# A new slot table for attention, initial loads in another order, zero products, rotation from PSUM, and finer scan ticks

### Which function is being tuned?

```python
B, L, H = 8, 512, 128
D = GAMMA ** jnp.abs(n - m)
Q, K, V = xpos(X @ W_Q), xpos(X @ W_K, downscale=True), X @ W_V
p = softmax(einsum('bqd,bkd->bqk', Q, K)) * D
attn = einsum('bqk,bkv->bqv', p, V)
...
probs = softmax(xf @ router_w + router_b)      # 64 experts of width 32, top 8
tw, ti = top_k(probs, 8); tw = tw / sum(tw)
routed = sum over e of cw_e * (silu(xf @ W1 + B1) @ W2 + B2)   # cw_e: the token's weight of expert e
shared = sum of 2 MLPs (128 -> 256 -> 128, silu)
...
state = tanh(state * exp(A) + Bu_t)            # 512 steps, 32 states
y = states @ C_w.T + C_b + x @ D_w.T + D_b
...
x = x + attn(layernorm(x)); x = x + ffn(layernorm(x)); x = x + scan(layernorm(x)); x = x + ffn(layernorm(x))
```

### What does the change do?

- The slots of attention's stages and of the first block's preparation are other ones; the number of attention slots stays.
- The rotary and decay tables (1 MB and 0.45 MB) are loaded by SyncE's queue behind the first two and three batches of X, where ScalarE's queue loaded them from the start.
- Products of zeros (128x512, into bank 7, read by nobody) are issued: four at the start of PE's program, and one at each of four slots in and before the first batches of attention.
- VectorE's rotary product reads the projection's bank instead of ScalarE's copy, and it is now that product that frees the bank. `turned` and `rot` have two buffers.
- The scan gives 21 steps to 8 slots (before: 8 to 3), and inside layer norms, top-8 search, reciprocal and gate choice there are more places where a due step is issued. The reciprocal of 128x256 is cut in four.

Two tiles, `gate_hi` and `gate_lo`, also stand elsewhere in the list of SBUF tiles.

```diff
 ATTEND = {
-    "stats": -22, "aggregate": -22, "rstd": -23, "nmean": -19, "apply": -18, "transpose": -3, "x_turned": -5,
-    "q": -1, "k": 3, "values": -1, "copy_q": 3, "copy_k": 10, "copy_values": 8, "rotate_q": 7, "rotate_k": 11,
-    "turn_q": 10, "add_q": 10, "turn_k": 11, "add_k": 11, "split": 18, "split_low": 46, "score": (33, 33, 42, 45),
-    "maximum": (34, 35, 39, 40), "exp": (32, 33, 41, 44), "weights": (37, 44, 46, 48), "decay": (37, 39, 45, 47),
-    "out": (46, 47, 51, 51), "scale": 50, "x": 52,
+    "stats": -28, "aggregate": -27, "rstd": -32, "nmean": -19, "apply": -13, "transpose": 1, "x_turned": -4,
+    "q": 4, "k": 5, "values": 11, "copy_q": 3, "copy_k": 5, "copy_values": 11, "rotate_q": 7, "rotate_k": 8,
+    "turn_q": 1, "add_q": 5, "turn_k": 1, "add_k": 9, "split": 18, "split_low": 30, "score": (35, 35, 40, 43),
+    "maximum": (31, 33, 37, 39), "exp": (32, 33, 37, 44), "weights": (40, 40, 47, 49), "decay": (38, 38, 43, 44),
+    "out": (45, 49, 52, 52), "scale": 48, "x": 52,
...
-CONSTANTS, CONSTANTS_LOW = ATTEND_LAST + -85, ATTEND_LAST + -64
+IDLE_FIRST = 4
+IDLE_AT = {ATTEND_FIRST - 16: 1, ATTEND_FIRST + 7: 1, ATTEND_FIRST + 12: 1, ATTEND_FIRST + 35: 1}
+CONSTANTS, CONSTANTS_LOW = ATTEND_LAST + -69, ATTEND_LAST + -51
...
-STEPS_IN, SLOTS_IN = 8, 3
+STEPS_IN, SLOTS_IN = 21, 8
...
-    "stats": -59, "aggregate": -54, "normalise": -69, "transpose": -43, "turned": -46, "logits": -39,
-    "high": -49, "low": -13, "maxima": -42, "replace": -41, "below_max": -36, "tanh": -40, "reciprocal": -33,
-    "choose": -25, "scale": -22, "gateT": -19, "gate_copy": -23,
+    "stats": -56, "aggregate": -55, "normalise": -67, "transpose": -39, "turned": -38, "logits": -35,
+    "high": -46, "low": -17, "maxima": -38, "replace": -36, "below_max": -34, "tanh": -35, "reciprocal": -26,
+    "choose": -25, "scale": -22, "gateT": -17, "gate_copy": -24,
...
         raw = sb("raw", [P, 2, L], within=attn)
-        turned = sb("turned", [P, 2, L], within=attn)
-        rot = sb("rot", [P, 2, L], within=attn)
+        turned = sb("turned", [P, 2, 2, L], within=attn)
+        rot = sb("rot", [P, 2, 2, L], within=attn)
...
             load_x(1)
+            sp.dma_start(rope[:], ropes).then_inc(w_rope, 16)
             load_x(2)
+            sp.dma_start(dtab[:], Dtab).then_inc(w_decay, 16)
...
-                    sp.wait_ge(emptied[PROJECTED[i]], fills(PROJECTED[i], "attend", "qk"[i], b) + 1)
-                    if b > 0:
-                        sp.wait_ge(qk_ready, 2 * (b - 1) + i + 1)
+                    sp.wait_ge(raw_ready[i], b + 1)
+                    if b > 1:
+                        sp.wait_ge(qk_ready, 2 * (b - 2) + i + 1)
                     for half in range(2):
-                        sp.dma_start(turned[half * HALF:(half + 1) * HALF, i],
+                        sp.dma_start(turned[half * HALF:(half + 1) * HALF, b % 2, i],
...
         def _(pool):
+            nc.gpsimd.memset(p[:, 0], 0.0).then_inc(idle_ready, 1)
...
                     pool.wait_ge(w_rope, 16)
-                nc.gpsimd.tensor_tensor(turned[:, i], turned[:, i], rope[:, 2 * i + 1], ALU.mult).then_inc(turn_step, 1)
+                nc.gpsimd.tensor_tensor(turned[:, b % 2, i], turned[:, b % 2, i], rope[:, 2 * i + 1], ALU.mult).then_inc(turn_step, 1)
...
-                pool.wait_ge(rot_ready, 2 * b + i + 1)
+                pool.wait_ge(emptied[PROJECTED[i]], fills(PROJECTED[i], "attend", "qk"[i], b) + 1)
                 pool.wait_ge(turn_step, 2 * b + i + 1)
-                nc.gpsimd.tensor_tensor((qT, kT)[i][:, b % 2], rot[:, i], turned[:, i], ALU.add).then_inc(qk_ready, 1)
+                nc.gpsimd.tensor_tensor((qT, kT)[i][:, b % 2], rot[:, b % 2, i], turned[:, b % 2, i], ALU.add).then_inc(qk_ready, 1)
...
-            act.dma_start(rope[:], ropes).then_inc(w_rope, 16)
-            act.dma_start(dtab[:], Dtab).then_inc(w_decay, 16)
...
                             act.wait_ge(turned_in[i], 32 * b)
-                            act.wait_ge(rot_ready, 2 * (b - 1) + i + 1)
-                        nc.scalar.copy(raw[:, i], ps[PROJECTED[i]][:]).then_inc(emptied[PROJECTED[i]], 1)
+                        nc.scalar.copy(raw[:, i], ps[PROJECTED[i]][:]).then_inc(raw_ready[i], 1)
...
         def _(dve):
-            def ln_stats(n, x, i=0):
+            def ln_stats(n, x, i=0, tick=None):
...
+                    if tick and k == 1:
+                        tick()
...
-            def ln_aggregate(n, i=0):
+            def ln_aggregate(n, i=0, tick=None):
...
+                if tick:
+                    tick()
...
                             dve.wait_ge(w_rope, 16)
-                        dve.wait_ge(emptied[PROJECTED[i]], fills(PROJECTED[i], "attend", what, b) + 1)
-                        if b > 0:
-                            dve.wait_ge(qk_ready, 2 * (b - 1) + i + 1)
-                        nc.vector.tensor_tensor(rot[:, i], raw[:, i], rope[:, 2 * i], ALU.mult).then_inc(rot_ready, 1)
+                        dve.wait_ge(raw_ready[i], b + 1)
+                        if b > 1:
+                            dve.wait_ge(qk_ready, 2 * (b - 2) + i + 1)
+                        bank = PROJECTED[i]
+                        nc.vector.tensor_tensor(rot[:, b % 2, i], ps[bank][:], rope[:, 2 * i], ALU.mult).then_inc(emptied[bank], 1)
...
                             dve.wait_ge(emptied[S1], fills(S1, "scan_out", "direct", c) + 1)
-                        ln_stats(job(i, c), block_of(c))
+                        ln_stats(job(i, c), block_of(c), 0, tick)
...
-                        ln_aggregate(job(i, c))
+                        ln_aggregate(job(i, c), 0, tick)
...
                         dve.wait_ge(emptied[S1], before_logits + 1)
+                        tick()
...
                             last = nc.vector.match_replace(lg[:, 1, k], top[:, k], lg[:, 0, k], LOWEST)
+                            if k == 1:
+                                tick()
...
                         dve.wait_ge(route_step, job(i, c) * ROUTE + 4)
-                        nc.vector.reciprocal(den[:], den[:]).then_inc(route_step, 1)
+                        tick()
+                        for k in range(G):
+                            last = nc.vector.reciprocal(den[:, k], den[:, k])
+                            if k < G - 1:
+                                tick()
+                        last.then_inc(route_step, 1)
...
+                        tick()
...
                         nc.vector.tensor_reduce(gsum[:], gate[:], AX_X, ALU.add).then_inc(route_step, 1)
+                        tick()
...
             def attend(s):
+                if s in IDLE_AT:
+                    keep_running(IDLE_AT[s])
...
                     last.then_inc(filled[S1], 1)
+            def keep_running(n):
+                for _ in range(n):
+                    nc.tensor.matmul(ps[7][:], p[:, 0, 0:P], p[:, 0], start=True, stop=True)
...
+            pe.wait_ge(idle_ready, 1)
+            keep_running(IDLE_FIRST)
...
```

More of the change, by code:

```diff
@@ L293, in program @@
         yT = sb("yT", [P, 512])
+        gate_hi = sb("gate_hi", [2 * NE, 512], F32R)
+        gate_lo = sb("gate_lo", [NE, 512], F32R)
         xh = [sb(f"xh{i}", [P, 512], F32R) for i in range(2)]
@@ L296, in program @@
         gateT = [sb(f"gateT{i}", [2 * NE, 512]) for i in range(2)]
-        gate_hi = sb("gate_hi", [2 * NE, 512], F32R)
-        gate_lo = sb("gate_lo", [NE, 512], F32R)
         lg = sb("lg", [P, 2, G, NE])
@@ L312, in program @@
         w_ffn = sem("w_ffn")
+        idle_ready = sem("idle_ready")
         consts_ready = sem("consts_ready")
@@ L321, in program @@
         turned_in = [sem("turned_in_q"), sem("turned_in_k")]
-        rot_ready = sem("rot_ready")
+        raw_ready = [sem("raw_ready_q"), sem("raw_ready_k")]
         turn_step = sem("turn_step")
@@ L875, in stages @@
                     dve.wait_ge(emptied[S0], fills(S0, "finish1", "transpose", c) + 1)
-                    ln_stats(c, block_of(c), 1)
+                    ln_stats(c, block_of(c), 1, tick)
                     tick()
                 for c in due(s, "scan_in", "aggregate"):
-                    ln_aggregate(c, 1)
+                    ln_aggregate(c, 1, tick)
                     tick()
```

### Where does the old version spend its time?

One profiled execution on the slowest core, in us unless ns is written; L12 is line 12 of the kernel. 1 busy time (PEld: TensorE's weight loads), 2 busy tenths in 40 slices (PEclk: granted clock), 3 DMA queues, 4 the chain that ended last, 5 costly groups with the idle time before them and its releaser, 6 DMA issues.

```text
span 717.9 us, 10211 instructions
## 1 busy us (share of the span) xinstructions
PE 670.8 (93%) x2897; PEld 451.9 (63%) x2897; DVE 515.0 (72%) x1628; ACT 448.6 (62%) x1186; POOL 324.6 (45%) x306
## 2 busy tenths in 40 slices
PE   2799898899999999999999999999999999999997
PEld 1477676677666656566665566556756566777774
DVE  2488989486948686859696967777586867586653
ACT  3466533566656767665767667667667674666673
POOL 1646584526363626252535343443425252626242
PEclk9899999999999999999999999999999999999999
DMA  4652210919291919192655648291909393749490
GB/s 142 161 135 71 75 45 16 211 31 207 50 218 35 217 24 212 31 193 57 144 108 122 127 97 168 60 190 42 213 12 195 68 192 72 171 102 206 93 214 23
DMA packets 54113, 85.24 MB, mean 119 GB/s; under 512 B 6693, under 2 KB 15529, under 8 KB 53929
## 3 DMA queue, kind: packets, MB, share of 16 engines
q1 hardware_dynamic: 53768, 83.09, 54.1%
q10 hardware_dynamic: 288, 1.51, 0.6%
HBM read 76.18 MB, written 4.19 MB: 112 GB/s over the span
## 4 chain that ended last, share of the span: by engine, by line
PE 55%; DVE 25%; ACT 10%; issue 6%; POOL 3%; DMA 1%; POOLq 0%; DVEq 0%; ACTq 0%
PE bank L978 12%; DVE hid L775 6%; PE bank L994 6%; PE bank L995 6%; PE bank L996 6%; PE bank L899 5%; DVE u L799 5%; PE bank L975 3%; ACT st L656 3%; PE bank L924 3%; PE bank L969 3%; PE bank L915 3%; ACT bank L640 3%; PE bank L970 2%; POOL hid_lo L570 2%
## 5 line engine op out<-in xcount | busy, mean ns | idle before, releaser
L570 POOL TENSOR_TENSOR hid_lo<-hid,hid_hi 128x512 fp32r<-128x512 f32 x112 | 144.0, 1286 | 312.8 <-ACT hid_hi L650 299.7
L640 ACT ACTIVATE bank<-bank,b 128x512 f32<-128x512 f32 x256 | 166.9, 652 | 70.6 <-PE bank L996 68.9
L775 DVE TENSOR_TENSOR hid<-bank,spread 128x512 f32<-128x512 f32 x256 | 174.7, 683 | 47.3 <-PE bank L975 27.5
L978 PE MATMUL bank<-hid,w 128*128 128x512 f32 x366 | 186.6, 592 | 0.0
L994 PE MATMUL bank<-xh,w1l 128*128 128x512 f32 x320 | 178.2, 557 | 1.3 <-DVE hid L775 1.3
L656 ACT ACTIVATE st<-u 128x2 f32<-128x2 f32 x512 | 104.2, 203 | 104.3 <-DVE u L799 103.4
L799 DVE SCALAR_TENSOR_TENSOR u<-st,aexp,bank 128x2 f32<-128x2 f32 x512 | 107.5, 210 | 85.5 <-ACT st L656 85.3
L995 PE MATMUL bank<-xl,w1h 128*128 128x512 f32 x320 | 126.6, 395 | 0.0
L996 PE MATMUL bank<-xh,w1h 128*128 128x512 f32 x320 | 126.1, 394 | 0.0
L994 PEld LDWEIGHTS bank<-xh,w1l 128*128 128x128 f32 x320 | 60.5, 189 | 39.3 <-issue 18.6
L650 ACT CAST hid_hi<-hid 128x512 fp32r<-128x512 f32 x137 | 83.2, 608 | 1.0 <-DVE hid L775 0.8
(11 more groups left out here) (101 smaller groups left out, 888.4 us busy)
## 6 DMA issues: line engine op xcount, KB each, us to landing
spread<-gates SPq DMA_DIRECT2D x256, 256.0 KB, 9.2
turned<-raw SPq DMA_DIRECT2D x32, 128.0 KB, 2.4
w<-W SPq DMA_DIRECT2D x10, 256.0 KB, 3.5
res<-X SPq DMA_DIRECT2D x8, 256.0 KB, 5.5
gates<-gateT SPq DMA_DIRECT2D x16, 128.0 KB, 2.2
gateT<-gates SPq DMA_DIRECT2D x16, 128.0 KB, 6.2
out<-res SPq DMA_DIRECT2D x8, 256.0 KB, 9.5
rope<-ropes ACTq DMA_DIRECT2D x1, 1024.0 KB, 5.4
```

What stands on the lines that cost most here:

```text
L570: nc.gpsimd.tensor_tensor(hid_lo[:, n % NPB], hid[:, n % NSB], hid_hi[:, n % NPB].bitcast(F32), ALU.subtract).then_inc(lo_pool, 1)
L640: nc.scalar.activation(act_out, hid_ps[n % NHP][:], ACT.Silu, bias=b1[:, j:j + 1]).then_inc(silu_ready, 1)
L775: nc.vector.tensor_tensor(hid[:, n % NSB], hid_ps[n % NHP][:], spread[:, r // GC % NGB, r % GC], ALU.mult).then_inc(gated_ready, 1)
L978: nc.tensor.matmul(y[:], w2[:, cols], hid[:, n % NSB], start=(j == 0), stop=(j == NH - 1)).then_inc(used, 1)
```

### What were the times without the change?

| what | us |
|---|---|
| median of 3 runs | 719.02 (718.26 to 720.33) |
| the profiled execution, its own time | 719.86 |
| its span in the profile | 717.9 |
| PE busy | 670.8 (93%) |
| VectorE (DVE) busy | 515.0 (72%) |
| ScalarE (ACT) busy | 448.6 (62%) |
| GpSimd (POOL) busy | 324.6 (45%) |

### Did it help?

The kernel now needs 3.3% less time.

| kernel | median us | ratio to before, 95% interval |
|---|---|---|
| before | 719.54 | |
| changed | 695.50 (694.68 to 696.71) | 0.9672 (0.9655 to 0.9690) |

The change took 24 us away, 3.3%. The forecast was 709 us with a range of 701 to 718 us: the direction was right, the size less than half of what was measured.

What follows compares the result with a forecast made beforehand. It took the first load, then half-clock PE, to bound the start, and nearly full PE later, except VectorE at attention's end. 3 + 3 + 3 - 1 + 1.5 + 1.5 = 11 us, less 1 for VectorE, gave 709 us, range 701 to 718.

Steps and rivals of the forecast that it cites:

- The scan's term: Jobs sharing slots with the scan: finer ticks shorten the step chain and VectorE's long pieces before a gate product, 1.5 us.
- The earlier load: Kernel start: with the table loads moved back, the first batch of X lands some 3 us earlier, moving the whole start.
- The zero products: Start: four leading ones, if they raise PE's clock, shrink 7.5 us of cold work by about 3; others cost 1 net.
- That second stretch: From 24 us on, PE falls silent and its clock drops to 0.50; filling or closing the gap gives back about 3 us.
- what VectorE swallows of the early gain: Attention's end: the same work stays on VectorE, so part of the early gain can be waited away; 1 us taken off.
- The feared loss: Bank held until VectorE's rotation: 16 projections wait some 0.7 us each, retuned slots lose more, 725 us; slower given 0.09.
- attention's end: VectorE is nearly full while PE lacks 3.9 us; preparation spread otherwise may recover 1 to 2 us, summed as 1.5.
- the start's terms: Earlier X 3 us, cold work shortened 3, second silent and half-clock stretch 3, less 1 for zero products in PE's queue.

### Why the prediction had the direction right and the size wrong

The main causes of the 24 us are two. First, the kernel reached the first product of its expert layers at 115.2 us instead of 128.4 us. Second, the eleven jobs (blocks of 512 tokens through an expert layer) that share their slots with the scan took 406.4 us instead of 417.8, because due scan steps are now issued at more places between VectorE's pieces of 0.2 to 1 us where they used to wait. With the scan's part alone put back the kernel took 708.2 us, and these jobs 418.1 us again.

**The scan's term failed.** The prediction gave the finer ticks and the pace 1 to 2 us, because PE lacked only 4.6 us in 100 there; measured were 11.4 us. Idle time of PE was the wrong bound. While the length of the jobs fell by 11.4 us, PE's silent time fell by 4.8 us (15.4 to 10.6) and its busy time for the same products by 6.6 us (402.4 to 395.8), both at a granted clock of 1.00. So "95% busy" did not mean that only 5% was to be had. That PE's records contain waiting is argued from this, and from one and the same product whose records range from 0.39 to 0.80 us; it was not shown by itself. VectorE's rows left the room: it stood idle for 107.9 of 417.8 us while it was, with ScalarE, what every scan step went through.

**The mechanism was right in its direction.** Finer places do shorten the step chain. A due step that finds no place is run alone behind the slot's work, in the rows 0.48 us after the last, before VectorE's next gate product. In the slot with the gate's scale, the old order ran sum, reciprocal and product from one step to the next in 1.13 us (491.43 to 492.56 us in the trace of before); the new one fits one more step in, and the next gate product starts 1.89 us behind the last (471.12 to 473.01) instead of 2.35 (490.82 to 493.17). PE makes its next first product only when a gate product has emptied a bank: it stood idle for such a product 25 times, 12.1 us in all, between 210 and 600 us before, and 20 times, 8.8 us, between 200 and 580 us after. Without the four places between the gate's small dependent operations the kernel took 701.7 us and these jobs 5.6 us more, 4.6 of it in two of a job's 20 slots. Without the reciprocal's cut they took 0.6 us more, without the layer norms' places 0.4 us, and without any of them 8.9 us, the kernel 705.7 us. The prediction named "VectorE's long pieces"; the longest, the reciprocal of 1.75 us, was worth least for its length. The pace of 21 steps in 8 slots was worth 1.1 us in the jobs.

Which slot a step waits in matters more than how many wait. Of the 512 steps, 241 came directly behind another step on VectorE before, and 183 after. They were 198 without the gate's places, for 5.6 us, but 207 without the layer norms' places, for 0.4 us: there one slot of the job lost 1.7 us and others made up 1.3. Why the gate's slots make nothing up was not separated.

**The earlier load was right in its mechanism and was worth more.** Predicted were 3 us for taking 1.45 MB of tables out of the first batch's way. The batch landed 4.3 us earlier. With the tables' loads put back alone attention's first batch ended 7.1 us later, as PE was at half clock when it came, and the kernel took 703.8 us, 8.3 us more. In its trace, 7.0 us longer, 4.1 us are gone by the first expert product, and 2.7 us in a stretch of half clock in the first job whose cause stays open.

**The zero products were credited with too much.** The prediction gave them 3 us for the cold start, less 1 us for their own time, and let them share 3 us for the second cold stretch. Without all of them the kernel took 697.0 us, 1.5 us more and within the noise; the first batch ended 0.9 us later. The first projections did run at half clock then (3.78 against 1.98 us), but with the zeros PE spends time on products between the projections too. The second stretch of half clock, at 27 to 33 us before, did not return without the zeros. (The 2.08 and 1.13 us that the prediction read as two projections are the two records of one; the ratio of the two is the same.)

**That second stretch was worth more than predicted, and the reason is not settled.** Predicted were 3 us. Half clock for 6.8 us costs at most 3.4 us, an estimate for a full PE (in the first job of three variants it cost 2.7 to 2.8 us, measured), and the silence of 2.3 us ahead of it came on top. It stayed away with the zeros gone, with the old slot table, and with the old loads. Hence none of these three alone removed it. What is left is the rotation that reads the bank with its second buffers, or any two parts together; undoing the rotation alone was not tried. For the rotation speaks that in the trace of before the silent stretch follows a chain of a rotary product of 1.69 us and a negated mean of 1.22 us on VectorE, and that the rotary product takes at most 0.69 us after the change; this is argued, not shown.

**A loss of 3 us went unseen.** The prediction took off 1 us for what VectorE swallows of the early gain. In the changed kernel a 128x256 operation of VectorE took 3.72 us, from 93.62 us on, beside three GpSimd products that ended at 97.06 us, and PE stood still for 2.95 us from 96.72 us on. With the loads put back it took 0.41 us and with the old slot table 0.62 us, and attention's sixth batch then followed 3 us sooner. So the effect of loads and table on the first expert product, 4.1 and 1.2 us, is smaller than at the first batch's end, 7.1 and 2.5 us, and the parts cannot be added up to the 13.2 us there.

**The feared loss did not come.** The strongest way to slower was that banks held until VectorE's rotation would keep PE waiting 0.7 us sixteen times, for 725 us (11 us more than before would have been 730). Batches of attention follow each other every 11.8 us in the steady part both before and after: the bank is wanted again only a batch later. At attention's end, predicted at 1 to 2 us, 1.5 us were gained.

In sum, the start's terms were 8 us net, and 11.7 were measured at the first batch's end; attention's end was given 1.5, less 1, and made 1.5. The scan's term was 1.5 us; 11.4 were measured, and that is most of the miss.

### What carries over to other kernels?

When short steps of a dependent chain are threaded through an engine's other work, ask for each slot which steps are left over and run alone while the engine is idle; here places between small dependent operations were worth 5.6 us and cutting the longest operation 0.6 us. Look for room in the idle time of the engines that the chain runs through; the idle time of the matrix engine alone (4.8 of 11.4 us here) did not bound the gain. At the start, order loads by first use before anything else, and measure zero products for the clock by leaving them out.

### What did the runs show of the hardware?

- VectorE's operations with two operands in SBUF took longer beside products of GpSimd. The rotary product of 128x512 took 1.69 us beside a GpSimd product (its minimum is 0.67), and the 128x4 product for the negated mean ran 1.22 us in the median against 0.16 us where GpSimd was quiet; it ended with GpSimd's operation (23.33 and 23.32 us). One 128x256 operation lasted through three GpSimd products in a row, 3.72 us against 0.41. With one operand in PSUM the rotary product took 0.68 to 0.69 us in all sixteen cases. The Trainium skill, page "GPSIMD Engine Reference", section "Specifications", says that GpSimd's SBUF interfaces are shared with VectorE and that they contend with VectorE instructions that have two SBUF inputs. The traces agree: 1.69 us with both operands in SBUF, at most 0.69 us with one in PSUM.
- The first products of a launch ran at half clock in every trace (1.06 us for a record of a 128x512 product against 0.59 later): zeros from 1.3 us until the clock rose at 7.0 us in the changed kernel and at 4.2 to 7.5 us in its variants, or, without zeros, the first real ones from 8.05 us until 14.2 us. The windows' clock column has no entry before that first rise and prints 1.00 there. The Trainium skill, page "TensorE: Matmul & The Clock Gate", section "What's actually happening", says that the throttled state is the default and activity releases it; the traces agree.
- Zeros that end too early do not help: with X at 8.07 us, zeros until 7.5 us and 5.1 us of silence, PE's clock was 0.50 when its first real product came at 12.68 us.
